# Two attention layers on one core: the step tiles of VectorE made by GpSimd, and six instead of eight tiles on the plain adjacency

**Profiler page.** The page is one execution under the profiler, slowest core; times in us unless marked ns, Lnnn a source line. Parts: engine busy times, 40 slices in busy tenths (PEclk is TensorE's granted clock), DMA queues, the critical chain, the costliest instruction groups (busy, mean ns, idle before and its releaser), DMA issues.

```text
span 1163.9 us, 32620 instructions
## 1 busy us (share of the span) xinstructions
PE 1093.4 (94%) x13096; PEld 947.0 (81%) x13096; DVE 965.6 (83%) x1797; ACT 830.2 (71%) x695; POOL 3.6 (0%) x8
## 2 busy tenths in 40 slices
PE   6969899998989898989999998999998998999996
PEld 2439899998989898989845447998998998999442
DVE  4768989899998989898688326998898899798675
ACT  1269898989898989998245348887887788694551
POOL 0000000000000000000000000000000000000000
PEclk9989999999999999999999999999999999999999
DMA  8850111011010011110140112000100010000412
GB/s 355 339 241 39 39 38 39 39 38 39 7 41 33 39 39 39 38 39 3 56 127 37 73 39 73 19 20 21 38 20 21 20 37 21 20 20 2 144 49 95
DMA packets 21142, 70.90 MB, mean 61 GB/s; under 512 B 2848, under 2 KB 3744, under 8 KB 16384
## 3 DMA queue, kind: packets, MB, share of 16 engines
q1 hardware_dynamic: 20992, 68.66, 16.1%
HBM read 60.07 MB, written 8.59 MB: 59 GB/s over the span
## 4 chain that ended last, share of the span: by engine, by line
PE 75%; DVE 12%; ACT 6%; issue 5%; DMA 2%; DVEq 0%; SPq 0%; ACTq 0%; POOL 0%
PE psum L1020 36%; PE psum L1012 15%; PE psum L1016 8%; PE psum L989 5%; PE psum L1089 4%; ACT steps L447 4%; PE psum L1153 2%; DVE arena L737 2%; PE psum L1130 2%; DVE arena L734 2%; PE psum L1054 2%; DVE num L748 2%; DMA arena<-adjT 1%; DVE prod L694 1%; DMA feat<-xT 1%
## 5 line engine op out<-in xcount | busy, mean ns | idle before, releaser
L447 ACT ACTIVATE steps<-arena,thr_unit 128x1024 fp8e4<-128x1024 f32 (+1 forms) x464 | 667.8, 1517 | 28.3 <-DVE arena L737 28.0
L1020 PE MATMUL psum<-arena 128*128 128x99 bf16 (+1 forms) x8192 | 605.5, 229 | 13.8 <-DVE arena L737 5.6
L1020 PEld LDWEIGHTS psum<-arena 128*128 128x128 fp8e4 x8192 | 564.0, 98 | 16.7 <-issue 15.2
L1012 PE MATMUL psum<-arena 128*128 128x198 bf16 x2048 | 317.5, 252 | 30.3 <-DVE arena L737 17.5
L1016 PE MATMUL psum<-arena,near 128*128 128x99 bf16 x2048 | 301.9, 211 | 0.0
L734 DVE TENSOR_TENSOR arena<-steps,near 128x256 uint32<-128x256 uint32 (+1 forms) x464 | 247.4, 536 | 40.1 <-ACT steps L447 25.6
L1012 PEld LDWEIGHTS psum<-arena 128*128 128x128 fp8e4 x2048 | 203.9, 100 | 32.9 <-issue 32.0
L1016 PEld LDWEIGHTS psum<-arena,near 128*128 128x128 fp8e4 x2048 | 202.0, 99 | 0.0
L737 DVE SCALAR_TENSOR_TENSOR arena<-steps,near 128x256 uint32<-128x256 uint32 (+1 forms) x368 | 183.7, 499 | 0.0
L748 DVE TENSOR_REDUCE num<-psum 128x132 f32<-128x396 f32 (+1 forms) x256 | 134.6, 565 | 44.8 <-PE psum L1020 41.4
L989 PE MATMUL psum<-w_proj,feat 128*128 128x512 f32 x256 | 114.8, 603 | 12.8 <-DMA feat<-xT 10.2
(11 more groups left out here) (76 smaller groups left out, 533.4 us busy)
## 6 DMA issues: line engine op xcount, KB each, us to landing
arena<-adjT SPq DMA_DIRECT2D x16, 1024.0 KB, 10.7
arena<-rows SPq DMA_DIRECT2D x16, 1024.0 KB, 4.7
arena<-rows SPq DMA_DIRECT2D x16, 512.0 KB, 3.7
feat<-xT SPq DMA_DIRECT2D x4, 1024.0 KB, 10.9
arena<-x SPq DMA_DIRECT2D x16, 256.0 KB, 2.8
x_keep<-arena SPq DMA_DIRECT2D x16, 256.0 KB, 2.0
arena<-x_keep SPq DMA_DIRECT2D x16, 256.0 KB, 2.8
out<-arena SPq DMA_DIRECT2D x16, 256.0 KB, 2.1
```

The costliest lines, as they stand in the source:

```text
L447: nc.scalar.activation(steps[:, lay.step_slot[use], 0:lay.W], row(lay, s % 2), ACT.Sigmoid, bias=thr_unit[:, s % 2, 0, t:t + 1], scale=BIG ...
L1012: nc.tensor.matmul(bank_out(lay, it, 0, 2), masks(lay, t % MASK_SLOTS, 0)[:, at], src.rearrange("p m c -> p (m c)"), start=first, stop=(t ...
L1020: last = nc.tensor.matmul(bank_out(lay, it, m, m + 1), masks(lay, t % MASK_SLOTS, m)[:, at], src[:, m, :], start=(first and m == 0), stop= ...
```

**Timings so far.**

- median of three runs: 1168.3 us (1164.67 to 1169.78)
- the profiled execution's own time: 1165.67 us
- its span: 1163.9 us, 32620 instructions
- TensorE matmuls, busy: 1093.4 us (94%)
- VectorE, busy: 965.6 us (83%)
- ScalarE, busy: 830.2 us (71%)
- GpSimd, busy: 3.6 us (0%), 8 instructions
- VectorE's compares (L706): 48, 61.4 us
- mean granted TensorE clock: 0.977

**Computes.**

```python
# layer 0: 16 heads of 32; adj is symmetric, 0/1, 2048 x 2048
seq = (x @ W_seq).reshape(N, H, DH)
score1 = jnp.einsum('nhd,d->hn', seq, a1)
score2 = jnp.einsum('nhd,d->hn', seq, a2)
scores = leaky_relu(score1[:, :, None] + score2[:, None, :], 0.2)
scores = scores + (1.0 - adj)[None] * -65500.0
hidden = jnp.einsum('hij,jhd->ihd', softmax(scores), seq).reshape(N, D_IN)
x = layernorm(x + elu(hidden @ W_out + b_out))
```

**Modification.** GpSimd gets a loop of its own that makes the step tiles 4, 9 and 14 of every unit, gated by the loaded row, by the unit's thresholds, and by VectorE having used the step tile before (there is one `step_v`, as before). It writes a byte of 56 (0x38, the 1.0 of the 8-bit type) where VectorE wrote 1.0. VectorE's compare is gone, and it waits on the same semaphore for the tile. Of 16 tiles now 6 (0, 3, 6, 9, 12, 15) use the plain adjacency, in place of 8 (the even ones), so VectorE makes mask 1 for ten tiles instead of eight.

```diff
--- before.py
+++ after.py
@@ -96,7 +96,7 @@
         return s % self.UH
 
 
-L0 = Layer("l0", 16, 2, (4, 9, 14), (0, 2, 4, 6, 8, 10, 12, 14))
+L0 = Layer("l0", 16, 2, (4, 9, 14), (0, 3, 6, 9, 12, 15))
 L1 = Layer("l1", 8, 4, (), ())
 LAYERS = (L0, L1)
 
@@ -202,6 +202,7 @@
         pe_gate = sem("pe_gate")
         act_gate = sem("act_gate")
         dve_gate = sem("dve_gate")
+        pool_gate = sem("pool_gate")
         S = {}
         for lay in LAYERS:
             for what in ("wa_made", "scores_ready", "scores_copied", "ab_ready", "bmax_part_made",
@@ -395,10 +396,32 @@
             nc.gpsimd.affine_select(out=ident[:, :], in_=ident[:, :], compare_op=ALU.not_equal, fill=1.0,
                                     base=0, pattern=[[-1, P]], channel_multiplier=1)\
                 .then_inc(ident_step, 1)
+            def pool_steps(lay):
+                n, mine, SB = lay.name, lay.vector_tiles, lay.SB
+
+                def compare(q, s, t):
+
+                    last_tile = T * s + (mine[mine.index(t) - 1] - (T if t == mine[0] else 0))
+                    pool.wait_ge(S[n, "masks_made"], T * SB * q + (last_tile + 1 + MASKS0))
+                    pool.sem_inc(pool_gate, 1)
+                    nc.gpsimd.tensor_scalar(step_v[:, 0:lay.W].bitcast(dt.uint8), row(lay, s % 2),
+                                            thr_unit[:, s % 2, 1, t:t + 1],
+                                            56.0, ALU.is_ge, ALU.mult)\
+                        .then_inc(S[n, "compare_made"], 1)
+
+                with pool.Fori(0, lay.Q, 1) as q:
+                    for s in range(SB):
+                        pool.wait_ge(S[n, f"row_loaded{s % 2}"], 16 * (SB // 2) * q + 16 * (s // 2 + 1))
+                        pool.wait_ge(S[n, "thr_made"], SB * q + (s + 1))
+                        for t in mine:
+                            compare(q, s, t)
+
             for lay in LAYERS:
                 pool.wait_ge(S[lay.name, "bmax_part_made"], 1)
                 nc.gpsimd.partition_all_reduce(bmax[:, 0:lay.H], bmax_part[:, 0:lay.H], P, RMAX)\
                     .then_inc(S[lay.name, "bmax_made"], 1)
+                if lay.vector_tiles:
+                    pool_steps(lay)
 
 
 
@@ -698,16 +721,6 @@
                         nc.vector.tensor_tensor(dst[:, :, :, 2, :], src, dst[:, :, :, 1, :],
                                                 ALU.subtract).then_inc(S[n, "lo_made"], 1)
 
-                def compare(q, s, t):
-
-                    last_tile = T * s + (mine[mine.index(t) - 1] - (T if t == mine[0] else 0))
-                    dve.wait_ge(S[n, "masks_made"], T * SB * q + (last_tile + 1 + MASKS0))
-                    dve.sem_inc(dve_gate, 1)
-                    nc.vector.tensor_scalar(step_v[:, 0:lay.W], row(lay, s % 2),
-                                            thr_unit[:, s % 2, 1, t:t + 1],
-                                            None, ALU.is_ge, saturate=False)\
-                        .then_inc(S[n, "compare_made"], 1)
-
                 def mask(q, s, t):
 
                     slot = t % MASK_SLOTS
@@ -792,8 +805,6 @@
                         if t == AHEAD and not first:
                             for b in range(BANKS):
                                 drain_bank(*before, b)
-                        if t + 1 in mine:
-                            compare(q, s, t + 1)
                         mask(q, s, t)
                         if not first and t in NORM_AT:
                             normalise(*before, NORM_AT.index(t))
```

**Estimate beforehand.** TensorE and VectorE both bind the first layer at 30.8 us a unit; VectorE's 26.1 + 3 x 3 us less 1.6 hidden gives 33.5, 2.7 more a unit, 43 in all: 1210 us, range 1142 to 1256 us.

**After the run.** The kernel now needs 14.1% more time.

| | before | after |
|---|---|---|
| median | 1167.9 us (4 runs) | 1331.5 us (4 runs, 1329.4 to 1335.4) |
| ratio of the runs | | 1.1408, 95% interval 1.137 to 1.1447 |
| span of the profiled execution | 1163.9 us | 1331.2 us |
| TensorE matmuls, busy | 1093.4 us | 1120.7 us (84%) |
| VectorE, busy | 965.6 us | 1045.7 us (79%) |

The kernel became 14% slower, 163.7 us. The loss lies in the first layer's attention: 48 GpSimd compares appear, and the tile that they make is waited for.

What follows compares the result with a forecast made beforehand.

Steps and rivals of the forecast that it cites:

- The main cause: First layer's attention: VectorE's masks with two SBUF inputs and GpSimd's SBUF-reading compare shut each other out; slower by over 0.5%, 0.60.
- VectorE's own work falls from 28.6 to 26.1 us a unit: First layer, VectorE: three compares of 1.28 us removed, two second masks of 0.68 us added, 2.5 us a unit less.
- TensorE gains 1.3 us a unit from two tiles fewer on the plain adjacency: First layer, TensorE: a plain tile costs 1.44 us, a whole one 2.07; two tiles changed save 1.3 us a unit.
- both engines, TensorE and VectorE, binding: First layer: VectorE busy 28.6 and TensorE 28.1 of 30.8 us a unit, so both were taken to bind.
- GpSimd's compare at 3 us: First layer, GpSimd: one compare of 2048 elements taken as one to two ScalarE steps of 1.99 us, 3 us.
- the forecast's own sum: VectorE a unit: 26.1 + 3 x 3 = 35.1 us, less about 1.6 hidden, 33.5 against 30.8.
- break-even: The length of a GpSimd compare at which the change costs nothing: put at about 1 us, and doubted.
- low case of one ScalarE step: Low end of the length assumed for GpSimd's compare: one ScalarE step for the same 2048 elements, 1.99 us.
- VectorE stands for the length of each compare, three times a unit: First layer: VectorE is stopped while GpSimd compares, adding 3 x 3 us to its 26.1 us a unit.
- Its latency fits between masks five tiles apart (8.8 us): First layer: GpSimd's compare of 3 us, as latency, fits the 8.8 us between the masks that use its tiles.
- The drain from PSUM hides 1.6 us a unit: First layer: the drain from PSUM may hide about 1.6 us a unit of VectorE's standing.

**Why the forecast had the right cause and a quarter of the loss.**

A unit is one head of 16 tiles, 16 of them in the first layer, and a mask is made from a step tile and the adjacency, both in SBUF. The kernel took 1331.5 us in place of 1167.9, ratio 1.1408 (1.137 to 1.1447). The forecast was 1210 us, with 1256 as the upper end.

**The main cause.** GpSimd's compare reads SBUF, and from the moment it gets in, VectorE's masks, with two inputs in SBUF, stand for about 4.3 us; three compares a unit, and 2.7 us more where VectorE waits for the result itself, make it lose 14.45 us a unit, pauses not counted. Shown from both sides: with compares of the same size on GpSimd added to the kernel before, for nobody to wait on, it took 1336.3 us; with the changed kernel's compares replaced by 7.0 us of fills that read nothing, all waits kept, it took 1150.8 us. That it is the reading, and not another difference between a compare and a fill, is argued from this pair.

**VectorE's own work falls from 28.6 to 26.1 us a unit: right.** In the changed kernel a unit of 41.26 us, 30.8 before, has 25.9 us left when VectorE's stalls are taken out.

**TensorE gains 1.3 us a unit from two tiles fewer on the plain adjacency: right in size, but I gave it no weight of its own.** That half alone took the kernel to 1150.6 us (ratio 0.9869, 0.9853 to 0.9886). I called both engines, TensorE and VectorE, binding; in every second unit VectorE waited 3.03 us for TensorE before, and that slack paid for the two added masks. With the compares on GpSimd replaced by fills, VectorE had three compares a unit less to make and the kernel took the same 1150.8 us: the relief of VectorE was worth nothing there. The reverse holds once VectorE is what all wait for: there the same half costs 17 us (1314.3 us without it, 1331.5 with it).

**GpSimd's compare at 3 us, "one to two" of ScalarE's 1.99 us: this step failed, and the size of the miss starts here.** At its shortest it takes 7.17 us. No row of before had a GpSimd compare, and an upper bound from another engine's row bounded nothing. By the forecast's own sum with 7.17 us in it, a unit would need 26.1 + 3 x 7.17 - 1.6 = 46.0 us and the kernel 1411 us, too much by 80: the next step was off the other way. The sum also puts break-even at (30.8 + 1.6 - 26.1) / 3 = 2.1 us a compare, and not at the 1 us that the forecast named; its own low case of one ScalarE step, 1.99 us, was no loss at all. The Trainium skill's page "GPSIMD Engine Reference", section 3.1, measures about 2.6 cycles an element for a two-input `tensor_tensor` and reckons at 1.2 GHz; by that, an estimate for 2048 elements is 4.4 us. The compare is another instruction, with one input tensor and a threshold. The measured 7.17 us is 4.2 such cycles an element, and with one operation in place of two it was 5.44 us, and the measurement decides.

**VectorE stands for the length of each compare, three times a unit: right in kind, wrong in form.** My 3 x 3 = 9 us measured 14.45 us: 6.98 us of waiting for a result that could not be made while VectorE was dense, plus two holds of 4.12 and 3.35 us. A hold is shorter than the compare. In the changed kernel one mask that was held from 350.20 us ran from about 355.0 - 0.69 = 354.3 us while GpSimd's compare ended at 357.05, 2.7 us later; the next one held, at 363.70, was likewise let go 2.7 us before the compare's end. The standing comes to 4.3 us a compare, a pause just before the hold counted in, and not to the compare's length. The Trainium skill's page "SBUF — State Buffer", section "Who interferes with whom", says that a VectorE instruction with two SBUF inputs contends with a GpSimd one that reads SBUF and not with one that only writes; its section "Terms" says that the loser blocks and that the ports are held for the full instruction. The first agrees with the runs (1336.3 against 1150.8 us). The second doesn't for masks against a GpSimd compare: they were held for 3.3 to 4.3 us of 7.17. It does for VectorE's own one-input compare, which in the kernel with unwaited compares was held for 6.8 us, until GpSimd's ended.

**Its latency fits between masks five tiles apart (8.8 us): half right.** Seven us of fills did fit, with 17.5 us of waiting in 400. Seven us of compare did not, since one a unit got nowhere behind a dense VectorE: its span was 13.99 us.

**The drain from PSUM hides 1.6 us a unit: not seen.** In the changed kernel's regular unit the third compare got in at a pause for ScalarE and held a mask ahead of the drain, which began 0.3 us before the compare ended. Counted without it, the forecast's own sum with measured terms is 26.1 + 14.45 + 0.94 = 41.5 us a unit, against 41.26.

What stays open: where GpSimd gets in. In the changed kernel it got in around a one-input reciprocal of VectorE at 350.03 us, and did not around a one-input copy at 334.97 us, 0.86 us after its own start. With unwaited compares added to the kernel before, it got in around that copy 0.69 us after its own start (293.29 us) and did not in a later unit, at 0.70 us (375.21). And in the changed kernel with eight plain tiles it got in ahead of a two-input instruction at 354.68 us, with no pause and no one-input instruction just before it. No run isolates what decides.

**What to carry to other kernels.**

Before work that reads SBUF goes to an idle GpSimd, count how much of VectorE's queue has two SBUF inputs: each such GpSimd instruction costs VectorE 3.3 to 4.3 us here (2048 floats a partition), or makes its own result wait until VectorE runs dry. Handing GpSimd work that only writes is another matter: with 7 us of fills in the compares' place the kernel took 1150.8 us, though VectorE had room to spare there. Size the GpSimd instruction from a row of GpSimd, and ask whether the engine relieved is the one that the rest waits for: with nothing in its way, taking three compares a unit off VectorE gained nothing (1150.8 against 1150.6 us). And time the halves of a double change alone: here the half that gained (1.3%) was hidden under the half that lost.

**What the runs showed of the hardware.**

- GpSimd's compare of 128 x 2048 floats into bytes against a per-partition threshold: 7.17 us at its shortest with a second operation, 5.44 us without; VectorE's, with one operation, took 1.28 us.
- Collision is not sharing. In the changed kernel's regular unit a GpSimd compare behind a dense VectorE gained nothing for 6.8 us and cost VectorE nothing; once a compare got in, the next two-input VectorE instruction was held, for 4.3 us less any pause before it, and let go 2.7 us before the compare's end. With one operation in place of two the holds were 3.3 and 2.5 us.
- VectorE's own compare, with one input, was held until the GpSimd compare's end where the two met: 8.10 us in place of 1.28.
- A held instruction counts as busy: with GpSimd's compares added to the kernel before, for nobody to wait on, VectorE shows 258.00 of 260 us busy, of which about 12.5 us in each 41 are standing. The mean of a group (1235 ns where its neighbour has 679, in the changed kernel) is what gives it away.
- A GpSimd fill of 5.22 us did not slow VectorE's masks (starts 0.60 us apart), but a one-input copy of 32 floats that began under it was recorded at 4.52 us, ending with the fill, and the ends of all behind it fell on the same moment.
